# Attention under a mask: projections leave psum by one ScalarE copy, GpSimd makes the low parts, and the items of a half batch are reordered

## The diff under test

A projection's bank is copied once, whole, by ScalarE into a new buffer `plain`, and this copy releases the bank; ScalarE then rounds the high part from `plain`, and GpSimd subtracts, for each of q and k of a phase, 1024 columns at once (`low_part`, at the start of the phase after the projections). VectorE makes no low parts any more. In the order of items, the attention item of a phase's last tile, the copy of its result and the row sums move behind the next phase's first tile; the transposition (`mt`) stands directly behind the last extra item of the phase before; the extras are spread anew; the row statistics (`st`) of the layer norm leave the residual's item. To make room, the ring of staged masks has three buffers in place of four, and a work buffer of the start is dropped.

```diff
--- before.py
+++ after.py
@@ -24,19 +24,18 @@
 
 
 
-    begin = {0: [("v", 3)], 1: [("o", 3)]}[pp]
+    begin = {0: [("v", 2)], 1: [("o", 3)]}[pp]
     extra = {
-        0: {0: [("prj", 0)], 2: [("prj", 1)], 3: [("prj", 2)], 4: [("prj", 3)], 5: [("o", 0)], 6: [("o", 1), ("o", 2)]},
-        1: {0: [("agg", 0), ("prj", 0)], 2: [("v", 0)], 3: [("prj", 1), ("scale", 0)], 4: [("v", 1), ("scale", 2)],
-            5: [("prj", 2), ("prj", 3), ("scale", 4)], 6: [("v", 2), ("scale", 6)]},
+        0: {1: [("v", 3)], 2: [("prj", 0)], 3: [("prj", 1)], 4: [("prj", 2)], 5: [("prj", 3)], 6: [("o", 0), ("o", 1)], 7: [("o", 2)]},
+        1: {1: [("prj", 0), ("agg", 0)], 2: [("prj", 1)], 3: [("v", 0), ("scale", 0)], 4: [("prj", 2), ("scale", 2)],
+            5: [("v", 1), ("scale", 4)], 6: [("scale", 6)], 7: [("prj", 3)]},
     }[pp]
-    order = [("att_before", 7), ("raw", 0), ("mt", 0)] + begin
+    after = {0: {7: [0, 1]}, 1: {0: [2, 3]}}[pp]
+    order = [("mt", 0)] + begin
     for j in range(8):
         order += [("max", (j, 0)), ("s", (j, 0)), ("s", (j, 1)), ("max", (j, 1))]
-        if j:
-            order.append(("att", j - 1))
-        if j == 1:
-            order += [("l", 0), ("l", 1)]
+        order += [("st", c) for c in after.get(j, [])]
+        order += [("att", j - 1)] if j else [("att_before", 7), ("raw", 0), ("l", 0), ("l", 1)]
         order += extra.get(j, [])
         if j % 2 == 0:
             order.append(("conv", j))
@@ -49,7 +48,7 @@
 PROLOGUE = [("conv", (0, False), 1), ("prj", 0, 0), ("prj", 1, 0), ("conv", (1, False), 1), ("prj", 2, 0), ("prj", 3, 0)]
 for _i, _more in enumerate([[("prj", 0, 1)], [("prj", 1, 1), ("conv", (2, False), 1)], [("prj", 2, 1)],
                             [("prj", 3, 1), ("conv", (3, False), 1)], [("v", 0, 1), ("conv", (0, True), 1)], [("v", 1, 1)],
-                            [("v", 2, 1), ("conv", (1, True), 1)], [("conv", (2, True), 1)]]):
+                            [("conv", (1, True), 1)], [("conv", (2, True), 1)]]):
     PROLOGUE += [("max", (_i, 0), 1), ("max", (_i, 1), 1)] + _more
 
 
@@ -107,7 +106,6 @@
         w_sb = [sb(f"w{n}", [P, KT, D]) for n in ("q", "k", "v", "o")]
         bias_row = sb("bias_row", [P, D])
         ident = sb("ident", [P, P])
-        ident0 = sb("ident0", [P, P])
         ones = sb("ones", [P, DH])
         eps = sb("eps", [P, 1])
         two = sb("two", [P, 1])
@@ -120,13 +118,15 @@
         place_t = sb("place_t", [P, T, 2])
         mrow = sb("mrow", [P, N], F32R)
         xt_sb = sb("xt_sb", [P, KT, N])
-        adj_u8 = [sb(f"adj_u8_{i}", [P, 2, N], U8) for i in range(4)]
+        adj_u8 = [sb(f"adj_u8_{i}", [P, 2, N], U8) for i in range(3)]
         mask_n = sb("mask_n", [P, T, N], BF16)
         mask_t = sb("mask_t", [P, T, N], BF16)
 
         staged = [sb(f"staged{i}", [P, 4, N], F32R) for i in range(4)]
         hi = [[t[:, 0], t[:, 2]] for t in staged]
         lo = [[t[:, 1], t[:, 3]] for t in staged]
+
+        plain = sb("plain", [P, 2, N])
         v_sb = sb("v_sb", [P, T, D])
         probs = [sb(f"probs{i}", [P, 2, N]) for i in range(RING)]
         psums = sb("psums", [P, 2, N])
@@ -147,14 +147,14 @@
         all_banks = [psum(f"ps{i}", [P, HALF]) for i in range(6)]
         ot_ps = psum("ot_ps", [P, 2, HALF])
 
-        names = ("wq_in wk_in wv_in wo_in bias_in xt0_in xt1_in adj_in0 adj_in1 adj_in2 adj_in3 x_in out_st w_pool "
-                 "ident_set const_set sel_set st_full pv_done max_full mt_full prj_full v_full l_full o_full "
+        names = ("wq_in wk_in wv_in wo_in bias_in xt0_in xt1_in adj_in0 adj_in1 adj_in2 x_in out_st w_pool "
+                 "ident_set const_set sel_set st_full pv_done max_full mt_full prj_full prj_out v_full l_full o_full "
                  "masked max_red m_done mrow0_done mrow1_done lo_done n_done half_done l_copied r_near newton y_sum y_stat y_aggr "
                  "y_rstd y_tail y_done p_ready hi_done v_ready ot_raw conv near_done sum_done xb_done")
         S = {n: sem(n) for n in names.split()}
         w_in = [S["wq_in"], S["wk_in"], S["wv_in"], S["wo_in"]]
         xt_in = [S["xt0_in"], S["xt1_in"]]
-        adj_in = [S[f"adj_in{i}"] for i in range(4)]
+        adj_in = [S[f"adj_in{i}"] for i in range(3)]
 
 
         def n_unit(s, j, f, h):
@@ -191,7 +191,7 @@
             if kind == "mt":
                 return S["mrow1_done"], n_row(s)
             if kind == "prj":
-                return S["lo_done"], n_prj(s + 2, idx)
+                return S["prj_out"], n_prj(s + 2, idx)
             if kind == "v":
                 return S["v_ready"], n_four(b + 1 if pp else b, idx)
             if kind == "l":
@@ -207,7 +207,7 @@
                 return not (last and pp == 1)
             if kind in ("att_before", "raw", "l"):
                 return not (first and pp == 0)
-            if kind in ("o", "agg", "scale"):
+            if kind in ("o", "st", "agg", "scale"):
                 return not first
             return True
 
@@ -221,11 +221,11 @@
         @block.sync
         def _(sp):
             def load_adj(b, c, transposed):
-                g = 4 * transposed + c
-                if b > 0 or g >= 4:
-                    sp.wait_ge(S["conv"], b * 8 + (g - 3))
+                n = n_conv(b, c, transposed) - 1
+                if n >= 3:
+                    sp.wait_ge(S["conv"], n - 2)
                 src = (adjt_v if transposed else adj_v)[b, c]
-                sp.dma_start(adj_u8[g % 4][:], src).then_inc(adj_in[g % 4], 16)
+                sp.dma_start(adj_u8[n % 3][:], src).then_inc(adj_in[n % 3], 16)
 
             def load_xt(b, f):
 
@@ -288,7 +288,7 @@
             def scores(s, r, j, f, banks):
 
                 if j == 0 and f == 0:
-                    pe.wait_ge(S["lo_done"], n_prj(s, 3))
+                    pe.wait_ge(S["lo_done"], s * 2 + 2)
                     pe.wait_ge(S["mrow0_done"], s + 1)
                 if j == 0 and f == 1:
                     pe.wait_ge(S["mrow1_done"], n_row(s))
@@ -476,13 +476,6 @@
                                         in1=place[rows, 0:T // 2].to_broadcast([DH + 2 * T, T // 2, P]),
                                         op=ALU.mult).then_inc(S["mrow0_done"], 1)
 
-            def low_part(s, r, k, bank):
-                which, f = k % 2, k // 2
-                fs = slice(f * HALF, (f + 1) * HALF)
-                dve.wait_ge(S["hi_done"], n_prj(s, k))
-                nc.vector.tensor_tensor(out=lo[r][which][:, fs], in0=bank[:], in1=hi[r][which][:, fs].bitcast(F32),
-                                        op=ALU.subtract).then_inc(S["lo_done"], 1)
-
             def residual(b, c, bank):
                 if c == 0:
                     dve.wait_ge(S["xb_done"], b + 1)
@@ -490,6 +483,8 @@
                 ys = y[:, 2 * c:2 * c + 2, :]
                 nc.vector.tensor_tensor(out=ys, in0=bank[:].rearrange("p (t d) -> p t d", t=2), in1=ys,
                                         op=ALU.add).then_inc(S["y_sum"], 1)
+
+            def statistics(b, c):
                 dve.wait_ge(S["y_sum"], n_four(b, c))
                 for t in range(2 * c, 2 * c + 2):
                     nc.vector.bn_stats(stats[:, t, :], y[:, t, :]).then_inc(S["y_stat"], 1)
@@ -540,10 +535,10 @@
                             maxima(s + 1, b + pp, *idx, banks)
                         elif kind == "mt":
                             rows(s, banks[0])
-                        elif kind == "prj":
-                            low_part(s + 2, (r + 2) % 4, idx, banks[0])
                         elif kind == "o":
                             residual(b - 1, idx, banks[0])
+                        elif kind == "st":
+                            statistics(b - 1, idx)
                         elif kind == "agg":
                             aggregate(b - 1, slice(0, T))
 
@@ -563,9 +558,7 @@
                 if kind not in BANKS_OF:
                     continue
                 banks = [bank for bank, _ in ring.take(kind, idx, -1, pp)]
-                if kind == "prj":
-                    low_part(pp, pp, idx, banks[0])
-                elif kind == "max":
+                if kind == "max":
                     maxima(0, 0, *idx, banks)
             drive(body)
 
@@ -580,11 +573,13 @@
             nc.vector.tensor_tensor(out=ot[:, 1, fs], in0=ot[:, 1, fs], in1=rsum[:, fs], op=ALU.mult).then_inc(S["half_done"], 1)
             early, late = slice(0, T // 2), slice(T // 2, T)
             out_banks = [ring.take("o", c, B, 0)[0][0] for c in range(4)]
-            residual(B - 1, 0, out_banks[0])
-            residual(B - 1, 1, out_banks[1])
+            for c in range(2):
+                residual(B - 1, c, out_banks[c])
+                statistics(B - 1, c)
             aggregate(B - 1, early)
-            residual(B - 1, 2, out_banks[2])
-            residual(B - 1, 3, out_banks[3])
+            for c in range(2, 4):
+                residual(B - 1, c, out_banks[c])
+                statistics(B - 1, c)
             aggregate(B - 1, late)
```

(34 more changed lines are left out.)

## What the kernel has to compute

```
q, k, v = x @ Wq, x @ Wk, x @ Wv                       # x (8, 1024, 256), split in 4 heads of 64
sim  = einsum('bhid,bhjd->bhij', q, k) * 64 ** -0.5
sim  = where(adj[:, None], sim, -max)                  # adj (8, 1024, 1024), about 1 in 128 set
attn = softmax(sim)
out  = einsum('bhij,bhjd->bhid', attn, v)              # heads side by side again
y    = layernorm(x + out @ Wo + bo, eps=1e-5)          # no gain, no shift
```

## Where the time went without the edit

| | |
|---|---|
| median of three runs | 970.2 us (969.8 to 970.31) |
| the profiled execution, its span | 969.91 us, 968.0 us |
| TensorE (PE) busy | 884.2 us, 91% |
| VectorE (DVE) busy | 778.2 us, 80% |
| GpSimd (POOL) busy | 668.1 us, 69% |
| ScalarE (ACT) busy | 573.1 us, 59% |
| chain that ended last, by engine | PE 71%, DVE 18%, ACT 5%, issue 4%, DMA 1% |
| PE's granted clock, mean | 0.989 of full speed |
| DVE idle before the low parts (L483), for ACT | 77.0 us |
| POOL idle before a sum, for the row sums (L353) / for the exponentials (L618) | 129.0 us / 105.0 us |

### One profiled run, no edit

The page is one execution under the profiler, slowest core; times in us unless marked ns, Lnnn a source line. Parts: engine busy times, 40 slices in busy tenths (PEclk is TensorE's granted clock), DMA queues, the critical chain, the costliest instruction groups (busy, mean ns, idle before and its releaser), DMA issues.

```text
span 968.0 us, 13315 instructions
## 1 busy us (share of the span) xinstructions
PE 884.2 (91%) x4504; PEld 452.1 (47%) x4504; DVE 778.2 (80%) x1840; ACT 573.1 (59%) x906; POOL 668.1 (69%) x237
## 2 busy tenths in 40 slices
PE   6899999989999899998999989998999989999874
PEld 2444454444545454454544545444444445445433
DVE  4889877888788887888787887878877887788596
ACT  4556757456774576646676475754767457662651
POOL 0057596947979299774979749695697938979514
PEclk9999999999999999999999999999999999999998
DMA  4300021000320013000140001400023000200021
GB/s 157 99 22 23 12 88 44 23 12 12 106 81 13 20 44 120 23 23 11 45 130 12 22 12 44 131 23 12 12 69 106 23 22 1 88 1 1 1 87 44
DMA packets 39825, 43.97 MB, mean 45 GB/s; under 512 B 1744, under 2 KB 35664, under 8 KB 39760
## 3 DMA queue, kind: packets, MB, share of 16 engines
q1 hardware_dynamic: 39760, 43.13, 13.9%
HBM read 34.73 MB, written 8.39 MB: 45 GB/s over the span
## 4 chain that ended last, share of the span: by engine, by line
PE 71%; DVE 18%; ACT 5%; issue 4%; DMA 1%; DVEq 0%; SPq 0%; ACTq 0%
PE ot_ps L315 22%; PE ps L299 12%; PE ps L335 11%; PE ps L325 7%; DVE ps L460 6%; PE ps L363 6%; PE ps L343 6%; PE ps L303 4%; DVE ps L439 4%; PE ps L353 3%; DVE staged L483 2%; ACT probs L618 2%; ACT staged L639 2%; DVE y L491 2%; DVE stats L495 1%
## 5 line engine op out<-in xcount | busy, mean ns | idle before, releaser
L793 POOL TENSOR_TENSOR psums<-psums,probs 128x2048 f32<-128x2048 f32 x90 | 410.1, 4557 | 59.5 <-ACT probs L618 51.9
L618 ACT ACTIVATE probs<-ps 128x512 f32<-128x512 f32 x512 | 287.1, 596 | 205.2 <-DVE ps L439 199.7
L460 DVE CUSTOM_DVE_ANT_0 ps<-ps,mask_n 128x512 f32<-128x512 f32 x512 | 341.8, 711 | 57.1 <-PE ps L325 57.0
L439 DVE TENSOR_TENSOR ps<-ps,mask_t 128x512 f32<-128x512 f32 x512 | 322.5, 697 | 9.9 <-PE ps L303 9.9
L299 PE MATMUL ps<-staged 64*128 64x512 f32 x1536 | 230.7, 404 | 31.1 <-ACT probs L618 8.7
L315 PE MATMUL ot_ps<-probs,v_sb 128*64 128x512 f32 x1024 | 247.2, 606 | 0.3
L793 POOL TENSOR_TENSOR psums<-probs 128x2048 f32<-128x2048 f32 x15 | 68.8, 4585 | 182.1 <-PE ps L353 129.0
L299 PEld LDWEIGHTS ps<-staged 64*128 64x128 f32 x1536 | 145.1, 187 | 82.5 <-issue 32.2
L325 PE MATMUL ps<-staged 64*128 64x512 f32 x512 | 124.3, 477 | 20.6 <-DVE mx L460 10.7
L315 PEld LDWEIGHTS ot_ps<-probs,v_sb 128*64 128x64 f32 x1024 | 62.7, 136 | 115.4 <-issue 95.2
L325 PEld LDWEIGHTS ps<-staged 64*128 64x128 f32 x512 | 51.7, 184 | 132.1 <-issue 58.5
(11 more groups left out here) (65 smaller groups left out, 617.4 us busy)
## 6 DMA issues: line engine op xcount, KB each, us to landing
xt_sb<-in_xt_dram SPq DMA_DIRECT2D x16, 512.0 KB, 3.5
adj_u<-in_adj_dram SPq DMA_DIRECT2D x32, 256.0 KB, 6.2
adj_u<-in_adjt_dram SPq DMA_DIRECT2D x32, 256.0 KB, 2.7
y<-in_x_dram SPq DMA_DIRECT2D x8, 1024.0 KB, 5.8
out_dram<-y SPq DMA_DIRECT2D x16, 512.0 KB, 2.9
wq<-in_wq_dram SPq DMA_DIRECT2D x1, 256.0 KB, 2.6
wk<-in_wk_dram SPq DMA_DIRECT2D x1, 256.0 KB, 5.7
wv<-in_wv_dram SPq DMA_DIRECT2D x1, 256.0 KB, 7.6
```

The source lines that it names most:

```text
L439: nc.vector.tensor_tensor(out=banks[h][:], in0=banks[h][:], in1=mask_t[:, j, f * HALF:(f + 1) * HALF], op=ALU.add).then_inc(S["masked"], 1)
L460: nc.vector.tensor_tensor_reduce(out=banks[h][:], in0=banks[h][:], in1=mask_n[:, i, f * HALF:(f + 1) * HALF], scale=1.0, scalar=-3.0e38, o ...
L618: nc.scalar.activation(probs[j % RING][:, h, f * HALF:(f + 1) * HALF], banks[h][:], ACT.Exp, scale=SCALE).then_inc(S["p_ready"], 1)
L793: nc.gpsimd.tensor_tensor(out=psums[:], in0=(probs[0] if j == 1 else psums)[:], in1=probs[j % RING][:], op=ALU.add).then_inc(S["sum_done"], 1)
```

## Forecast, written ahead of the run

The prediction took TensorE's in-order stream, stalled by psum banks freed late, as the bound. Projections 27 us, turn 17 us and statistics 10 us make 54 us; less 6 us, it forecast 922 us, range 900 to 948 us.

## On the chip

The edit saved 5.1% of the run time.

| | before | after |
|---|---|---|
| median | 970.0 us (968.71 to 970.31) | 920.3 us (917.38 to 922.89) |
| ratio, 95% interval | | 0.949 (0.9463 to 0.9516) |
| profiled execution, its span | 969.91 us, 968.0 us | 917.38 us, 915.7 us |
| transposition to transposition, first half of a batch | 58.0 us | 55.4 us |
| the same, second half | 57.7 us | 52.7 us |

The change makes the kernel 5.1% faster: 49.7 us by the medians, where 48 us had been forecast. The last two rows are distances between starts of the transposition (379.09, 437.12 and 494.86 us before; 360.43, 415.82 and 468.51 us after), one per half batch, and the same in all later batches within 0.1 us. A value item (1.9 us of TensorE) moved from the second half to the first, so with that counted the first half became 4.5 us quicker and the second 3.1 us; together a batch takes 7.6 us less.

What follows compares the result with a forecast made beforehand.

Steps and rivals of the forecast that it cites:

- The projection's slot: Extra item's end to next attention item on TensorE: 0.77 us saved per projection, five slots in each of seven batches, 27 us.
- the bank's release: Projection's psum bank freed like a value item's, by one ScalarE copy instead of cast and VectorE subtraction: 0.77 us a slot.
- VectorE's relief: VectorE's queue: its 64 subtractions stop delaying maxima; no size of its own given.
- The turn: Turn to a batch's second half: left-over attention item fills the gap, two thirds of 3.8 us, seven times, 17 us.
- row sums a tile sooner: Row sums, asked for a tile sooner, would hold TensorE while GpSimd falls behind, 4.7 us in each of 15 half batches.
- The statistics: Layer norm's row statistics leave the place between residual and maxima: 1% of the chain, 10 us saved.
- The sum: Whole kernel: savings of 54 us less 6 us, that is 48 us off 970 us.
- The 6 us taken off: Deduction because VectorE sets the pace in tiles without an extra item and ScalarE has a second copy per projection.
- The rival: GpSimd falls behind and row sums hold TensorE 70 us, giving 992 us; chance of slower 0.08.

## Review

### Why the forecast was right, and where its parts were not

**The cause.** The kernel went from 970.0 to 920.3 us because two kinds of stall left TensorE's in-order stream: the one behind each projection, and the one at the turn from one half batch to the next. With the projections' old way out put back alone (ScalarE's cast, then VectorE's subtraction, which frees the bank) the changed kernel took 959.0 us; with the attention item, its copy and the row sums put back alone, 959.9 us. Without either of them about 1% of gain is left; with both it is 5.1%.

**The projection's slot, right in mechanism, too small in size.** The prediction compared two distances on TensorE, each from the end of an extra item to the next attention item: 0.77 us more behind a projection than behind a value item. It counted five such slots a batch: 27 us. The slot fell from 3.27 to 2.53 us, 0.74 us. But undoing it cost 38.7 us. What it had wrong is the count: in the new order with the old way out all eight projections of a batch stall (seven ahead of an attention item, one ahead of the transposition), and 0.74 us x 8 x 7 batches is 41 us. In the order of before two projections share one slot and one stands at the turn, so six distances a batch are of the long kind.

**Release or relief: both.** The prediction named the bank's release and gave VectorE's relief no term of its own; its 0.77 us hold both. With the bank held for 1.5 us after the product (1.3 us with the old way out) and VectorE relieved the kernel took 943.7 us, so the release should be worth at most about 23 us of the 38.7, which leaves some 15 us or more to VectorE's relief. With the bank released early but VectorE again waiting in its queue for ScalarE's rounding it took 1001.2 us, and TensorE stood 62.7 us for maxima, against 1.2 us in the changed kernel. There VectorE waited longer than it did with the old way out (147 us in all, against 91), so this number has the right sign and not the right size. On VectorE's side the runs point to the wait ahead of the next maxima rather than the work: where VectorE made the low parts from the copy, a tile later, a half batch with three of them, of 0.69, 2.11 and 0.84 us, took 53.2 us against 52.7; GpSimd made none in that run, so this is not a clean test. How the two sides add up was not measured without one of them overdone.

**The turn, too small.** The prediction put 17 us on the turn to the second half, two thirds of a 3.8 us loss. That turn gained 3.4 us by its work, 24 us in seven batches. Part of that loss was a projection's: the longest stop of TensorE at the turn of the kernel before, 1.41 us in its timeline, is for VectorE's subtraction.

```profile
448.08 0.96 PE L299 MATMUL ps<-staged 64*128 64x512 f32 x6 [1.41 <-DVE staged L483]
```

Nothing was put on the turn to the next batch's first half, where the attention item fills a gap as well: with the attention item, its copy and the row sums put back, second halves grew by 3.5 us and first halves by 1.9 to 3.4. With only the row sums put back the kernel took 922.5 us, so "row sums a tile sooner" is a few us at most.

**The statistics, right.** 10 us were forecast from their 1% of the chain; with them back in the residual's item, ahead of the next maxima, the kernel took 928.3 us, 8.0 us more. Their own share of the chain rose to 2% in the changed kernel all the same, so that the share gave nearly the right size was luck: what counted was that TensorE no longer stands for the maxima behind them, 0.69 us behind two output items with the statistics put back.

**The sum, right because its errors cancelled.** The new order with the old projections gained 11.4 us (970 x (1 - 0.9882)), where 27 us had been forecast for turn and statistics; the projections on top gained 38.7 us, where 27 us had been forecast. That the two came to 50 us, near the forecast 48, was luck. The parts depend on one another: undone singly, they cost 38.7, 39.6 and 8.0 us, 86 us in all, of a gain of 50. Two shares of the excess can be estimated from the traces, some 10 us each in seven batches: the new order has two more slots a batch for a projection to stall in than the old one, so the old way out costs more in it; and with the attention item back ahead of the transposition the new half's first tile holds no extra item at all, where the kernel before had a projection. Why each part needs the other beyond that was not settled by a run. The 6 us taken off for VectorE's pace and ScalarE's second copy were not tested.

**The rival.** GpSimd was to hold TensorE at the row sums for 70 us. It held it for 0.9 us, although its busy time rose from 668 to 743 us; the low parts went into time in which it had waited.

### What to carry to other kernels

In an in-order stream an extra item costs, on top of its own length, what its slowest consumer makes the next items wait for: compare its slot in the chain with that of a like item whose bank is freed by one copy, and count the slots in the order that will run. A cross-engine wait in the queue of the engine that everything else needs can cost more than the work behind it (here fills of 31 us in all, behind waits, made the kernel 81 us slower). Where a chain of small dependent steps starts a stage anew, leave a ready item of the stage before to fill it; and don't add up gains of parts that fill the same gaps.

### What the runs showed of the hardware

A VectorE subtraction with both inputs in SBUF (128x512, float32) took 0.68 us at the quickest and up to 4.9 us beside GpSimd's sums, ending some 0.55 us after the GpSimd operation did; with one input in PSUM it took 0.68 to 0.69 us in all 64 cases in the kernel before, with GpSimd busy 69% of the time. In the other direction a GpSimd operation of 0.20 us took 0.75 us beside such a subtraction. The Trainium skill, "SBUF — State Buffer", section "SBUF: two separate sides", says that the two engines share a port pair under an exclusive lock, taken for the whole instruction by whichever starts first, a GpSimd operation or a VectorE one with two SBUF inputs, the latter only against a GpSimd operation that reads SBUF. The traces agree: the 64 subtractions took 171 us with both inputs in SBUF, against 44 us with the bank as an input, and a fill without inputs took 0.485 us in all 64 cases. So in this kernel the low parts were cheap on VectorE with the bank as an input, or on GpSimd, and dear on VectorE from the copy (1006.8 us).
